# Four small loads issued ahead of the two halves of Wq in an attention and mixture-of-experts kernel on eight cores

## The edit

The four loads on `ld_tables` (bq, bkv, cosine, sine) are issued ahead of the two halves of Wq instead of behind them. Sizes, semaphores and all other instructions stay as they are.

```diff
             load_x(FIRST_SET + 1)
             wq = ins["L0_attn_Wq"].rearrange("(c p) n -> p c n", p=P)
-            for half, chunks in enumerate(HALVES):
-                sp.dma_start(raw_of(Q_PART)[:, chunks, :], wq[:, chunks, :]).then_inc(ld_wq[half], 16)
             sp.dma_start(b_qkv[:, 0:E], ins["L0_attn_bq"].partition_broadcast(P)).then_inc(ld_tables, 16)
             sp.dma_start(b_qkv[:, E:QKV], ins["L0_attn_bkv"].partition_broadcast(P)).then_inc(ld_tables, 16)
             sp.dma_start(cos_sb[:, :, :], ins["cos"]).then_inc(ld_tables, 16)
             sp.dma_start(sin_sb[:, :, :], ins["sin"]).then_inc(ld_tables, 16)
+            for half, chunks in enumerate(HALVES):
+                sp.dma_start(raw_of(Q_PART)[:, chunks, :], wq[:, chunks, :]).then_inc(ld_wq[half], 16)
             load_x(FIRST_SET + 2)
```

## What the kernel has to compute

```python
x = L0_attn_x
h = _layernorm(x)
q = (h @ Wq + bq).reshape(B, S, 16, 32)
kv = (h @ Wkv + bkv).reshape(B, S, 2, 4, 32)
q = apply_rope(q, pos)          # q * cos + rotate_half(q) * sin
k = apply_rope(kv[:, :, 0], pos)
...                             # window of 128 keys and 16 meta keys, softmax, values
x = x + _layernorm(attn(h) @ Wo + bo)
x = x + _layernorm(moe(_layernorm(x)))
```

## Baseline

| what | before |
|---|---|
| time, median of 3 runs | 191.6 us (184.01 to 192.72) |
| span of the profiled execution, slowest core (5) | 182.9 us |
| spans of the 8 cores | 178.5 to 182.9 us |
| TensorE busy (matmul) | 156.1 us, 85% |
| VectorE busy | 134.5 us, 74% |
| ScalarE busy | 95.1 us, 52% |
| GpSimd busy | 82.9 us, 45% |
| Loads: Wq | 2 of 512 KB, median 8.6 us to landing |
| Loads: bq, bkv | 256 KB, 128 KB as written to SBUF |
| Loads: cosine, sine | 96 KB each |

### Its profile

One profiled execution on the slowest core, in us unless ns is written; L12 is line 12 of the kernel. 1 busy time (PEld: TensorE's weight loads), 2 busy tenths in 40 slices (PEclk: granted clock), 3 DMA queues, 4 the chain that ended last, 5 costly groups with the idle time before them and its releaser, 6 DMA issues.

```text
span 182.9 us, 2835 instructions; the slowest of 8 cores (178.5 to 182.9 us)
## 1 busy us (share of the span) xinstructions
PE 156.1 (85%) x928; PEld 126.0 (69%) x928; DVE 134.5 (74%) x348; ACT 95.1 (52%) x238; POOL 82.9 (45%) x105
## 2 busy tenths in 40 slices
PE   0278858979978999999999999999949999999950
PEld 0166837957876389848864857999939888887830
DVE  2658698889899978988799998875982330448673
ACT  2072106789869976597695664103755330446050
POOL 0437277474744980486505917028700202244161
PEclk9999997987999999999999999999978999999996
DMA  5997940000000085000039000024000000000014
GB/s 138 261 231 112 332 170 0 5 0 2 0 0 5 0 266 252 4 0 0 0 133 365 24 4 0 0 66 120 0 0 0 4 0 0 0 0 0 4 57 172
DMA packets 5358, 12.46 MB, mean 68 GB/s; under 512 B 1120, under 2 KB 2144, under 8 KB 5088
## 3 DMA queue, kind: packets, MB, share of 16 engines
q1 hardware_dynamic: 5200, 11.76, 20.9%
q0 software_dynamic: 144, 0.52, 1.0%
HBM read 11.23 MB, written 1.05 MB: 67 GB/s over the span
## 4 chain that ended last, share of the span: by engine, by line
PE 55%; DVE 22%; DMA 7%; ACT 4%; POOL 4%; SPq 3%; issue 3%; POOLq 1%; ACTq 0%
PE t_bank L406 9%; PE t_bank L644 9%; DMA sin_sb<-sin 7%; PE s_bank L617 7%; PE t_bank L476 6%; PE t_bank L441 5%; DVE s_bank L1274 4%; PE t_bank L617 4%; ACT probs L763 3%; PE y_bank L644 2%; PE s_bank L468 2%; PE y_bank L502 2%; DVE rope_b L1205 2%; DVE pT L1260 2%; PE y_bank L406 2%
## 5 line engine op out<-in xcount | busy, mean ns | idle before, releaser
L763 ACT ACTIVATE probs<-s_bank,neg_max 128x272 f32<-128x272 f32 x64 | 30.4, 491 | 4.4 <-DVE neg_max L1274 4.3
L1274 DVE CUSTOM_DVE_ANT_0 s_bank<-s_bank,mask_sb 128x272 f32<-128x272 f32 x64 | 26.2, 470 | 1.4 <-PE s_bank L468 1.3
L1128 POOL TENSOR_TENSOR wu_lo<-wu_raw,wu_hi 128x512 fp32r<-128x512 f32 x6 | 7.7, 1290 | 27.1 <-ACT wu_hi L728 27.1
L476 PE MATMUL t_bank<-ident_sb,probs 128*128 128x128 f32 x128 | 17.9, 275 | 1.5 <-ACT probs L763 1.1
L468 PE MATMUL s_bank<-kT,qT 128*128 128x272 f32 x64 | 16.8, 349 | 1.9 <-ACT probs L763 1.1
L476 PEld LDWEIGHTS t_bank<-ident_sb,probs 128*128 128x128 f32 x128 | 14.2, 141 | 4.3 <-issue 2.4
L468 PEld LDWEIGHTS s_bank<-kT,qT 128*128 128x128 f32 x64 | 10.4, 196 | 5.8 <-ACT probs L763 4.0
L763 ACT ACTIVATION_READ_ACCUMULATOR probs<-s_bank,neg_max 128x1 f32 x64 | 13.3, 208 | 0.0
L728 ACT ACTIVATE pT<-t_bank 128x512 f32<-128x512 f32 x17 | 10.2, 604 | 4.8 <-PE t_bank L476 4.7
L1509 DVE TENSOR_TENSOR h_sb<-g_sb,s_bank 128x512 f32<-128x512 f32 x8 | 5.4, 684 | 9.6 <-PE s_bank L637 9.6
L617 PE MATMUL s_bank<-x2T_hi,wd_hi 128*128 128x256 f32 (+1 forms) x36 | 11.8, 327 | 0.0
(11 more groups left out here) (218 smaller groups left out, 451.1 us busy)
## 6 DMA issues: line engine op xcount, KB each, us to landing
raw<-wd SPq DMA_DIRECT2D x1, 2304.0 KB, 9.9
wu_raw<-wu SPq DMA_DIRECT2D x1, 2304.0 KB, 10.0
x_own<-x SPq DMA_DIRECT2D x4, 256.0 KB, 8.3
raw<-L_attn_Wq SPq DMA_DIRECT2D x2, 512.0 KB, 8.6
raw<-wo SPq DMA_DIRECT2D x1, 1024.0 KB, 12.3
out_rows<-x_own SPq DMA_DIRECT2D x4, 256.0 KB, 2.1
mask_sb<-masks SPq DMA_DIRECT2D x1, 544.0 KB, 12.3
x_other<-x SPq DMA_DIRECT2D x2, 256.0 KB, 4.4
```

The source lines that it names most:

```text
L476: last = nc.tensor.transpose(bank[:, j * P:(j + 1) * P], keys, ident[:, :])
L763: nc.scalar.activation(probs[:, h, :], s_bank[j][:, 0:KEYS], ACT.Exp, bias=neg_max[:, h:h + 1], scale=-1.0, accum_out=row_sum[:, h:h + 1]) ...
L1128: nc.gpsimd.tensor_tensor(wu_lo[:, e % BUFS, :], wu_raw[:, e, :], wu_hi[:, e % BUFS, :].bitcast(F32), ALU.subtract).then_inc(wu_lo_ready, 1)
L1274: nc.vector.tensor_tensor_reduce(out=s_bank[j][:, 0:KEYS], in0=s_bank[j][:, 0:KEYS], in1=mask_sb[:, t, :], scale=-SCALE, scalar=3e38, op0= ...
```

## On the chip

The edit cost 2.4% of the run time.

| what | before | after |
|---|---|---|
| time, median | 191.69 us (184.01 to 192.72) | 188.37 us (187.9 to 195.33) |
| ratio | | 1.0236, 95% interval 1.0207 to 1.0264: slower |
| span of the profiled execution, slowest core | 182.9 us (core 5) | 186.1 us (core 0) |
| mean span of the 8 cores | 180.75 us | 185.1 us |

The medians aren't to be compared with each other: executions in which one die runs slower lie some 4% above the rest, and they made up most of before's; the ratio, which is about +4.3 us on 184, leaves them out. All engines run the same instructions in the same order; only SyncE's loads changed places.

A forecast was written before the change was run, and what follows sets the result against it. VectorE's early wait for the sine table was taken as the bound; afterwards Wq lands at 19.6, the q bias starts at 24.3 instead of 22.8: 191.6 + 1.5, about 193.1 us. Range wider than this; rivals: up to 2 us gained, or 196 us.

The forecast's parts named there:

- That Wq, not the tables, would end the wait afterwards: Before the first scores: the tables' wait shrinks, and the q bias waits for the q product, which needs Wq's second half.
- When Wq would land: Landing of Wq's second half: 19.6 us taken instead of about 13.1, between about 17.5 (delay shared) and 20.7 (whole delay).
- Three steps of 4.7 us from landing to the q bias: After Wq's second half lands, in series: ScalarE's high part 1.06 us, GpSimd's low part 2.42, last four matmuls 1.20.
- That the tables' wait bound the kernel before: In the first 30 us VectorE waits for sine, landing at 20.7 us, then works almost without a break to 29.39.
- That work would be done earlier: Ahead of the q bias: about 2 us of VectorE work (20.70 to 22.79) is done earlier as the tables' wait shrinks.
- That the shift reaches the end: From the keys' transposes, 1.5 us later, stages bound by TensorE, VectorE and ScalarE in turn carry that shift to the end.

## Review

### Why the prediction was wrong

The prediction was about 193.1 us, 1.5 above before. The kernel is slower, with a ratio of 1.0236, about 4.3 us. Main cause: the second half of Wq lands about 4.1 us later, and TensorE, idle for 3 to 5 us while it waits, makes the q product at half speed (a granted clock of 0.50, recorded on seven of the eight cores), with VectorE, which adds the q bias to it, now waiting for it. With the idle time filled by twenty throwaway matmuls the ratio was 1.0125, with the changed kernel itself 1.0257 on the same chip. So about half of the loss (two fifths by the mean span of the cores) is what the idle time did to the clock, and the rest goes with the later arrival.

**That Wq, not the tables, would end the wait afterwards: right.** The chain after has the load of Wq's second half, 11.34 us from issue to landing, where before has that of sine with 13.19.

**When Wq would land: near for the slowest core, too late for the core it was worked out on.** 19.6 us was said, 6.5 later than the 13.1 of core 5. On that core the rounding of the second half started at 17.98, only 4.85 later. The 19.92 of core 0, the slowest after, agrees with 19.6 by luck: there it was 15.44 before. As a mean it moved by 4.1, from 14.79 to 18.91. Most of it comes from the biases: with these alone ahead Wq's second half moved by 3.3 us, with cosine and sine alone by 1.1.

**Three steps of 4.7 us from landing to the q bias: this step failed.** It counted the rounding (1.06 us), GpSimd's low part (2.42) and the last four matmuls at their time of before (1.20), and took the eight matmuls ahead of these as hidden behind GpSimd. After 3.98 us of idleness those eight took until 24.67 us, while the low part was ready at 23.47, and the last four took 1.91 instead of 1.20. Measured on that core, 0, from rounding to q bias: 6.70 us; as a mean of the cores 6.57, and 5.17 with TensorE kept busy by the twenty matmuls. On core 5 it was 6.70 too. The Trainium skill, "TensorE: Matmul & The Clock Gate", section "HAM oscillation — how this bites in real kernels", describes this: a wait for a transfer throttles TensorE, and the next group of matmuls starts at half clock. The trace agrees, with nothing done from 18 to 21 us and a clock of 0.50 from 21 to 26.5.

**That the tables' wait bound the kernel before: wrong for seven cores of eight.** The prediction read it from the slowest core, where sine landed at 20.7 us and VectorE waited 1.58 us for it. On the other seven the tables had landed at 17.0 to 19.6, before VectorE got there at 18.6 to 20.7. VectorE came late for a reason of its own: its normalisation of the next tile took 2.55 us on core 0, from 17.48 to 20.03, beside GpSimd's low part of Wq from 17.35 to 19.75. In the changed kernel, where it began ahead of that low part on all eight cores, it took 0.54. The Trainium skill, "SBUF — State Buffer", section "Who interferes with whom", tells of a port pair that VectorE or GpSimd, whichever comes first, holds for a whole instruction while the other waits; these rows fit that, but no run here took GpSimd's work away to show it. So the earlier tables removed a wait that one core had. On that core, 5, the q bias moved from 22.71 to 24.68 us, 1.97, near the 1.5 predicted, but by two errors that cancel: Wq came 1.6 us earlier than said, and the path from it took 2.0 longer. Its span grew by 1.6. The time is set by the slowest core, and the others lost more: on core 0 the q bias moved by 4.67 us.

**That work would be done earlier: right, and not enough.** After the change the halo's low part and the first biases of keys and values run while the q product is still being made. With the twenty matmuls, which kept TensorE at full speed on six cores, the way from Wq to the q bias was 5.17 us where before had 6.94, so some 1.8 us of Wq's delay are hidden. This fits that moving only cosine and sine ahead, with Wq 1.1 us later, cost nothing (ratio 0.9998), though five cores made the first groups of the q product at half speed there as well.

**That the shift reaches the end: right.** On every core the keys' transposes start 6.7 us behind the q bias, before and after. The mean of the q bias moved by 3.75 us and the mean span by 4.35.

The twenty matmuls gave back about 2.4 us of the time, but brought the q bias only 0.75 us nearer than in the changed kernel run beside them (1.7 against its first trace). The spans of the executions settle most of this: the average core gained 1.34 us, the slowest 2.40. The slowest core stood 2.84 us above the mean in the changed kernel and 1.78 with the twenty matmuls. What stays open is how much of that difference is chance, as it rests on four and five executions; in three executions of the changed kernel on the first chip the slowest stood 1.65 above.

### What to carry to other kernels

Before a small load goes ahead of a large one, look on every core at which engine waits for it: a table that the slowest core waits for may be early on the other seven, while a large load that nobody seems to wait for may have little slack, here one microsecond. When a load moves later, don't cost what follows at the speed of the trace before: TensorE, if it will now stand idle ahead of that work, can come back at half clock, and matmuls that were hidden behind another engine stop being so. And the time is the slowest core's, so a sum worked out on one core is a sum for that core.

### What the runs showed of the hardware

The loads of the same kernel land at different times on different cores: in the changed kernel run again, the second half of Wq was rounded from 14.98 us on core 6 and from 21.73 on core 7, whose span, 187.9 us, was the longest.
